# A graph network of four layers: the GAT node phase replaced by default rows beside the edge products and finished rows in the sums

**Profile.** The page is one execution under the profiler, slowest core; times in us unless marked ns, Lnnn a source line. Parts: engine busy times, 40 slices in busy tenths (PEclk is TensorE's granted clock), DMA queues, the critical chain, the costliest instruction groups (busy, mean ns, idle before and its releaser), DMA issues. The chain is left out here.

```text
span 2618.5 us, 41440 instructions
## 1 busy us (share of the span) xinstructions
PE 2184.1 (83%) x10580; PEld 1697.7 (65%) x10580; DVE 1637.1 (63%) x4478; ACT 1192.1 (46%) x2587; POOL 1209.4 (46%) x1030
## 2 busy tenths in 40 slices
PE   4469949996999996996999949977567589999775
PEld 3347738885888884774777738866222178888664
DVE  8758849996322323553799944459799932222397
ACT  3123338897222222332799933324477732222255
POOL 3545326775454442001788735510799622222075
PEclk8679979998999997998999969988899889999855
DMA  2153347775555554114699743423799831112153
GB/s 92 7 170 125 109 150 229 243 246 199 175 174 175 175 172 139 57 60 147 187 265 267 223 144 115 118 91 136 259 357 368 320 121 56 56 60 61 59 178 142
DMA packets 212729, 420.76 MB, mean 161 GB/s; under 512 B 47100, under 2 KB 48860, under 8 KB 211872
## 3 DMA queue, kind: packets, MB, share of 16 engines
q1 hardware_dynamic: 156960, 275.05, 30.7%
q0 software_dynamic: 55680, 144.72, 19.2%
HBM read 284.28 MB, written 148.32 MB: 165 GB/s over the span
## 5 line engine op out<-in xcount | busy, mean ns | idle before, releaser
L642 POOL DMA_INDIRECT qkv_xo<-x_d,other_idx x80 | 76.2, 952 | 442.9 <-PE qkv_ps_tk L631 414.9
L1370 DVE TENSOR_TENSOR qkv_prod<-qkv_ps_k,qkv_q 128x512 f32<-128x512 f32 x80 | 55.3, 692 | 313.0 <-PE qkv_ps_k L624 313.0
L1867 POOL DMA_INDIRECT ffn_x<-edge_out_d,place x80 | 125.8, 1573 | 238.8 <-DMA ffn_x<-x_d 225.2
L1411 ACT ACTIVATE values<-qkv_ps_v 128x512 f32 (+1 forms) x80 | 47.8, 598 | 392.6 <-PE qkv_ps_v L624 392.6
L1057 PE MATMUL agg_ps_r<-agg_v,agg_sel 128*128 128x256 f32 x320 | 132.6, 556 | 52.1 <-DVE agg_a L1192 27.2
L642 POOL DMA_INDIRECT res_g<-edge_out_d,place x80 | 109.9, 1374 | 142.7 <-DMA res_shift<-in_gat_b 127.2
L1359 DVE TENSOR_TENSOR qkv_x_o_lo<-qkv_ps_to,qkv_x_o_hi 128x512 fp32r<-128x512 f32 x80 | 55.3, 691 | 178.2 <-ACT qkv_x_o_hi L1399 178.2
L1604 PE MATMUL res_ps_y<-res_x,packed 128*128 128x512 f32 x160 | 92.4, 660 | 80.5 <-DMA res_x<-x_d 41.1
L942 ACT ACTIVATE agg_hi<-agg_ps_t 128x512 fp32r<-128x512 f32 x80 | 47.9, 599 | 226.7 <-PE agg_ps_t L631 226.7
L1661 POOL TENSOR_TENSOR sage_y<-sage_x,sage_half 128x512 f32<-128x512 f32 x80 | 103.7, 1296 | 84.8 <-ACT sage_z L696 66.3
L456 POOL DMA_INDIRECT table_d<-pay,slot x80 | 105.8, 1323 | 62.9 <-issue 62.9
(11 more groups left out here) (350 smaller groups left out, 7113.9 us busy)
## 6 DMA issues: line engine op xcount, KB each, us to landing
edge_out_d<-agg_o SPq DMA_DIRECT2D x80, 256.0 KB, 2.0
sage_x<-in_x SPq DMA_DIRECT2D x80, 256.0 KB, 3.2
x_d<-sage_z SPq DMA_DIRECT2D x80, 256.0 KB
qkv_nodes<-x_d SPq DMA_DIRECT2D x80, 256.0 KB, 2.9
xb_d<-qkv_nodes SPq DMA_DIRECT2D x80, 256.0 KB, 2.6
ffn_x<-x_d SPq DMA_DIRECT2D x80, 256.0 KB, 4.5
ffn_xb<-xb_d SPq DMA_DIRECT2D x80, 256.0 KB, 3.6
x_d<-ffn_z SPq DMA_DIRECT2D x80, 256.0 KB, 4.2
```

Source lines behind the costliest of these rows:

```text
L642: nc.gpsimd.indirect_dma_start(out=out, out_offset=None, in_=table, in_offset=bass.IndirectOffsetOnAxis(ap=idx[:, t.m:t.m + 1], axis=0)).t ...
L1370: nc.vector.tensor_tensor(prod[:, b, :], ps_k[:], q[:, b, :], ALU.mult).then_inc(k_read, 1)
L1867: nc.gpsimd.indirect_dma_start(out=x[:, r, :], out_offset=None, in_=s.edge_out, in_offset=bass.IndirectOffsetOnAxis(ap=order.place[:, t.m: ...
```

**Old kernel.**

- time, median of 3 (lowest to highest): 2621.41 us (2620.12 to 2621.57)
- the profiled execution: time, span: 2620.34 us, 2618.5 us
- busy share: PE, VectorE (DVE), ScalarE (ACT), GpSimd (POOL): 83%, 63%, 46%, 46%
- gat2: first to last score matmul: 1564.8 to 1739.6 us
- gat2 from 1600 us on: one gather of other rows, of key rows on POOL: 965 ns, 951 ns
- res2: 80 gathers of sums on POOL, one: 109.9 us, 1374 ns
- feed-forward phase, slices of 65.5 us from 1309 to 1506 us: DVE busy: 9, 9, 9 tenths

**Computes.**

```python
h = (x @ W.T).reshape(n, 8, 64)
e = leaky_relu(dot(h[src], a_src) + dot(h[dst], a_dst)) * (1 + et_emb[edge_type]) * edge_weight
e_max = zeros.at[dst].max(e);  e = exp(e - e_max[dst]);  e_sum = zeros.at[dst].add(e)
out = zeros.at[dst].add(h[src] * (e / (e_sum[dst] + 1e-10)))      # zero for a node without incoming edges
out = out + x
out = (out - mean) / sqrt(var + eps) * ln_gamma + ln_beta          # end of the layer
x = layernorm(x + out)                                             # between the layers
# fourth layer: attention over the edges by src, a node without outgoing edges gets 0
x = layernorm(x + attention(x))
```

**Patch.**

- `node_gat` is dropped. In gat2, a `DefaultRows` object walks over the 80 node tiles, two beside each of the 40 edge tiles: it makes for every node the row that it would have with a zero sum, and stores it. The first norm's mean and standard deviation are not measured there: x has mean zero, and its variance is kept by the feed-forward phase in a new array `s.var` (one more small copy per node tile).
- `weighted_sums` becomes `gat_rows`: for each of the 40 row tiles it also gathers x, adds it on TensorE, does both layer norms, and scatters the rows over the defaults, by destination.
- The output's default (`z4`) is made in qkv3 by a `NormedCopy` object, two node tiles beside each edge tile: load, two statistics, two aggregates, one root, one reciprocal, one shift, two scalings, store.

```diff
-def scatter_rows(nc, pool, t, idx, source, made, table, done):
+def scatter_rows(nc, pool, t, idx, source, made, table, done, last=None):
...
-                                 in_=source[:, b, :], in_offset=None).then_inc(done[b], 16)
+                                 in_=source[:, b, :], in_offset=None, bounds_check=last, oob_is_err=last is None).then_inc(done[b], 16)
...
-def weighted_sums(nc, s, order, name, values, weights, keys, small=0.0):
...
+def gat_rows(nc, s, order, name, values, weights, keys, table, out, affine, small):
...
+        @f.block.gpsimd
+        def _(pool):
+            def step(t):
+                t2, t7 = t.back(2), t.back(7)
+                if t.exists(ET):
+                    r = t.slot(8)
...
+                    gather(nc, t, order.key_idx, table, xk[:, r, :], gathered[r])
+                if t2.exists(ET):
...
+                    nc.gpsimd.tensor_tensor(xb[:, t2.slot(4), :], xk[:, t2.slot(8), :], shift[:], ALU.add).then_inc(xb_done, 1)
+                if t7.exists(ET):
+                    scatter_rows(nc, pool, t7, order.final_idx, z, z_done, out, scattered, last=N - 1)
...
+        @f.block.vector
+        def _(dve):
+            def step(t):
+                t2, t3, t4, t5, t6 = (t.back(k) for k in (2, 3, 4, 5, 6))
+                if t.exists(ET):
+                    sums.scale(dve, t)
+                    sums.select(dve, t)
...
+                if t2.exists(ET):
+                    dve.wait_ge(sums.summed_z, t2.m + 1)
...
+                    nc.vector.tensor_scalar(rz[:, t2.slot(4), H:2 * H], sums.ps_z[t2.slot(2)][:, 0:H], small, None, ALU.add).then_inc(z_added, 1)
+                if t3.exists(ET):
+                    dve.wait_ge(y_done, t3.m + 1)
+                    n1.chunk(dve, t3, ps_y[t3.slot(2)][:])
+                if t2.exists(ET):
+                    dve.wait_ge(z_added, t2.m + 1)
+                    nc.vector.reciprocal(rz[:, t2.slot(4), 0:H], rz[:, t2.slot(4), H:2 * H]).then_inc(rz_done, 1)
+                if t3.exists(ET):
+                    n1.moments(dve, t3)
+                if t2.exists(ET):
+                    r = t2.slot(4)
+                    dve.wait_ge(rz_done, t2.m + 1)
+                    if t2.reuses(2):
+                        dve.wait_ge(y_done, t2.m - 1)
...
+                    nc.vector.tensor_tensor(
+                        a[:, t2.slot(2), :].rearrange("p (b h d) -> p b h d", b=2, d=DH), sums.sum_heads(t2),
+                        rz[:, r, 0:H].rearrange("p (b h) -> p b h", b=2).unsqueeze(3).to_broadcast([P, 2, H // 2, DH]), ALU.mult).then_inc(a_done, 1)
+                if t3.exists(ET):
+                    dve.wait_ge(n1.stats_done, 2 * t3.m + 2)
+                    nc.vector.scalar_tensor_tensor(centred[:, t3.slot(2), :], ps_y[t3.slot(2)][:], n1.mv[:, t3.slot(4), 0:1], gain[:],
+                                                   ALU.subtract, ALU.mult).then_inc(centred_done, 1)
+                if t4.exists(ET):
+                    n1.invert(dve, t4)
+                if t5.exists(ET):
+                    dve.wait_ge(y2_done, t5.m + 1)
+                    n2.chunk(dve, t5, y2[:, t5.slot(4), :])
+                if t4.exists(ET):
+                    dve.wait_ge(centred_done, t4.m + 1)
+                    dve.wait_ge(n1.scale_done, t4.m + 1)
+                    dve.wait_ge(xb_done, t4.m + 1)
+                    if t4.reuses(4):
+                        dve.wait_ge(z_done, t4.m - 3)
+                    nc.vector.scalar_tensor_tensor(y2[:, t4.slot(4), :], centred[:, t4.slot(2), :], n1.rs[:, t4.slot(4), 0:1],
+                                                   xb[:, t4.slot(4), :], ALU.mult, ALU.add).then_inc(y2_done, 1)
+                if t6.exists(ET):
+                    n2.invert(dve, t6)
+                if t5.exists(ET):
+                    n2.moments(dve, t5)
+                if t6.exists(ET):
+                    n2.shift(dve, t6)
+            tiles(dve, ET, 6, step, U)
+        @f.block.scalar
+        def _(act):
...
+            def step(t):
+                t3, t5, t6 = (t.back(k) for k in (3, 5, 6))
+                if t.exists(ET) and not (t.known() and t.m == 0):
+                    sums.carry(act, t)
+                if t6.exists(ET):
+                    b = t6.slot(4)
...
+                    n2.apply(act, t6, z[:, b, :], y2[:, t6.slot(4), :]).then_inc(z_done, 1)
+                if t3.exists(ET):
+                    n1.root(act, t3)
+                if t5.exists(ET):
+                    n2.root(act, t5)
+            tiles(act, ET, 6, step, U)
+        @f.block.tensor
+        def _(pe):
+            def step(t):
+                if t.exists(ET):
+                    sums.sums(pe, t, (a_done, lambda n: n), (a_done, lambda n: n))
+                t = t.back(2)
+                if t.exists(ET):
+                    pe.wait_ge(a_done, t.m + 1)
+                    pe.wait_ge(gathered[t.slot(8)], 16 * t.turn(8) + 16)
+                    if t.reuses(2):
+                        pe.wait_ge(centred_done, t.m - 1)
+                    add_tiles(pe, s, ps_y[t.slot(2)][:], (xk[:, t.slot(8), :], a[:, t.slot(2), :])).then_inc(y_done, 1)
+            tiles(pe, ET, 2, step, U)
...
+class DefaultRows:
...
+    def prepare(self, pool, t):
+        a, b = self.pair(t)
+        tt = self.nc.gpsimd.tensor_tensor
...
+        tt(self.scaled[:, t.slot(2), :], self.x[:, a.slot(4), :], self.gain[:], ALU.mult).then_inc(self.made, 1)
+        for n in (a, b):
+            pool.wait_ge(self.loaded[n.slot(4)], 16 * n.turn(4) + 16)
...
+            tt(self.y[:, n.slot(8), :], self.x[:, n.slot(4), :], self.shift[:], ALU.add).then_inc(self.made, 1)
...
+    def own_gain(self, dve, t):
+        n = self.pair(t)[1]
+        dve.wait_ge(self.loaded[n.slot(4)], 16 * n.turn(4) + 16)
+        if t.reuses(1):
+            dve.wait_ge(self.combined, 2 * t.m)
+        self.nc.vector.scalar_tensor_tensor(self.own[:], self.x[:, n.slot(4), :], self.r[:, bass.ds(n.m, 1)], self.gain[:],
+                                            ALU.mult, ALU.mult).then_inc(self.own_done, 1)
+    def combine(self, dve, t, j):
+        n = self.pair(t)[j]
+        here = self.y[:, n.slot(8), :]
+        dve.wait_ge(self.made, 3 * t.m + 2 + j)
+        if j == 0:
+            self.nc.vector.scalar_tensor_tensor(here, self.scaled[:, t.slot(2), :], self.r[:, bass.ds(n.m, 1)], here,
+                                                ALU.mult, ALU.add).then_inc(self.combined, 1)
+        else:
+            dve.wait_ge(self.own_done, t.m + 1)
+            self.nc.vector.tensor_tensor(here, self.own[:], here, ALU.add).then_inc(self.combined, 1)
...
+def edge_products(nc, s, order, name, table, w_other, w_key, values, scores, dots=None, gain=None, shifted=None, normed=None, defaults=None):
...
+        copies = NormedCopy(nc, f, s, table, normed) if normed is not None else None
+        rest_rows = DefaultRows(nc, f, s, table, *defaults) if defaults is not None else None
+        LAG = 3 if copies else 2 if rest_rows else 1
...
                 gather(nc, t, order.key_idx, table, xk[:, r, :], g_key[r])
+                if rest_rows:
+                    rest_rows.prepare(pool, t)
...
+                scaled, now, before = t.back(2), t, t.back(1)
+                if rest_rows and t.known() and t.m == 0:
+                    rest_rows.ratios(dve)
+                if rest_rows and now.exists(ET):
+                    rest_rows.own_gain(dve, now)
+                    rest_rows.combine(dve, now, 0)
+                if copies and t.exists(ET):
+                    copies.moments(dve, t)
+                if copies and scaled.exists(ET):
+                    copies.scale(dve, scaled)
                 t = t.back(1)
                 if t.exists(ET):
                     b = t.slot(2)
...
                         v3 = prod[:, b, :].rearrange("p (h d) -> p h d", d=DH)
                         dve.wait_ge(v_read, t.m + 1)
                         nc.vector.tensor_tensor(prod[:, b, :], values[:, bass.ts(t.m, D)], arow[:], ALU.mult).then_inc(multiplied, 1)
+                        if rest_rows and now.exists(ET):
+                            rest_rows.combine(dve, now, 1)
                         dve.wait_ge(multiplied, t.m + 1)
                         nc.vector.tensor_reduce(part_s[:, b, :], v3, X, ALU.add).then_inc(reduced, 1)
+                        if rest_rows and now.exists(ET):
+                            rest_rows.chunk(dve, now, 0)
                         dve.wait_ge(reduced, t.m + 1)
                         dve.wait_ge(s_done, t.m + 1)
                         nc.vector.tensor_tensor(out, ps_s[:, 0:H], part_s[:, b, :], ALU.add).then_inc(s_read, 1)
-            tiles(dve, ET, 1, step)
+                elif rest_rows and now.exists(ET):
+                    rest_rows.combine(dve, now, 1)
+                    rest_rows.chunk(dve, now, 0)
+                if rest_rows and now.exists(ET):
+                    rest_rows.chunk(dve, now, 1)
```

(168 more changed lines are left out.)

227 lines of the change are left out of this document (85 added, 142 removed).

**Estimate beforehand.** The prediction took GpSimd to bound the changed edge products and a loop over TensorE the sums. Terms -252 + 100 + 148 + 15 + 5 gave +16 us: 2637 us, range 2575 to 2695 us.

**Outcome.** Change in run time: +5.1%.

The change makes the kernel slower: 2755.59 us, median of 4 runs (2751.85 to 2760.24), beside 2621.49 us before (2620.12 to 2622.14). The ratio is 1.0513, 95% interval 1.0495 to 1.0531. Its profiled execution took 2756.5 us, with a span of 2754.5 us.

A forecast was written before the change was run, and what follows sets the result against it.

The forecast's parts named there:

- The node phase, 252 us less: Dropped node phase, from about 1840 to 2092 us: removes 252 us for 80 tiles, some 2.9 us each.
- The edge products, 100 us more, from 6.9 us per step on GpSimd: gat2: added default rows make GpSimd the bound, 6.9 us per step against about 4.4 us of TensorE; 100 us more.
- The sums, 148 us more, from a loop of 5.3 us: Row-tile sums: a loop over TensorE raises the step from 1.9 to 5.3 us; with fill and drain 148 us more.
- VectorE's own 4.8 us: Row-tile sums: 1.91 us per step now plus 2.9 us of node-tile operations, together 4.8 us on VectorE.
- The copied variance, 15 us more: Feed-forward phase, VectorE nearly always busy: the variance copy adds 0.2 us for each of 80 tiles, 15 us more.
- the last layer, 5 us more: Last layer's edge products: the normed copy fits into VectorE's idle time, 5 us more for the drain.
- The faster side: Strongest way to faster: gathers stay at 0.95 us, GpSimd's step 6.3 us, sums at 4.8 us; about 2593 us.

**Why the prediction was wrong.**

The forecast was 16 us more; measured were 134 us more. The direction was right, the size of the added work was not.

The main cause of the measured outcome: the work of the dropped node phase cost more where it was put than it had cost alone. The stretch that lost the node phase became 234 us shorter; the edge products became 170.5 us longer and the sums 175 us longer. In the edge products a ring of waits through in-order queues, and VectorE held up while GpSimd reads SBUF, set the step together; in the sums a loop over TensorE and the same hold-up did. With a node tile's store put two places later in its queue and GpSimd's three operations in the edge products replaced by constant fills, the kernel took 2687.5 us instead of 2755.6; with TensorE doing the residual products before the sums and GpSimd's addition in the finished rows replaced by constant fills, 2699.9 us. Added, these gains are 68 + 56 = 124 us, close to the 119 us by which the forecast fell short; no run had all four edits, the fills leave work out, and the closeness is in part chance, as the new order also removes a loop that the forecast had counted in.

- **The node phase, 252 us less.** Right in kind: its stretch fell by 234 us, with the longer drain of the finished rows in it.
- **The edge products, 100 us more, from 6.9 us per step on GpSimd.** This is the step that failed. It was 8.85 us. Busy times of single engines were summed, GpSimd's to 6.9 us and VectorE's to 5.3 to 5.8 us; measured, they were busy for 6.5 us and 7.5 us of each step, and neither fills it. Two things were left out. First, VectorE's operations with two tiles in SBUF end only when GpSimd has stopped reading: the score product took 1509 ns on average instead of 692. With constant fills for GpSimd's operations it took 693 ns, and VectorE was busy for 5.2 us per step. Second, the in-order queues close a ring: gathers, transposes, ScalarE, store, the load behind the store, GpSimd's addition, the next gathers but one, 17.5 us for two steps. The later store alone brought the step to 8.64 us, the fills alone to 8.02, both to 7.10. That lies near the 6.9 us that were forecast without either, but GpSimd was then busy for only 127 of 160 us, and loads waited for VectorE to free their buffers for 149 of 260 us, so that GpSimd's own occupancy sets the step is not shown.
- **The sums, 148 us more, from a loop of 5.3 us** (a divided tile, TensorE's sums and residual products, the statistics, the next divided tile). The loop was right, its size was not: 6.40 us, and 175 us between first and last divided sum. Sums and residual products took 1.8 and 3.0 us in the step read, not 1.4 and 2.0. TensorE had been idle for 2.02 us before them, and from 2083.10 to 2085.00 us, when the first two products took 2.05 us, its granted clock was 0.50; the node phase's products had run at 0.95 to 0.97. VectorE's own 4.8 us were about right: with the residual products before the sums and constant fills for GpSimd's addition, the step was 4.98 us. With the new order alone it was 6.04, and the second residual operation took 2.0 us, against 0.74 beside fills; with the fills alone it was 6.37.
- **The copied variance, 15 us more, and the last layer, 5 us more.** Measured: 12 us in the feed-forward phase, 5.2 us behind the last layer's edge products.
- **The faster side**, gathers staying at 0.95 us and sums at 4.8 us: gathers in the edge products came to 1.06 and 1.15 us, and the sums ran at 6.40.

The Trainium skill, page "SBUF — State Buffer", section "SBUF: two separate sides", states that VectorE and GpSimd share one pair of SBUF ports as an exclusive lock, and that a VectorE operation with two SBUF inputs takes part in it only against a GpSimd operation that reads SBUF. By that rule constant fills on GpSimd, which read nothing, should free VectorE, and the traces agree: the score product took 692 ns before, 1509 ns on average beside GpSimd's multiplication and additions, 693 ns beside fills.

**What to carry to other kernels.**

Before moving elementwise work beside another stage, list which VectorE operations there read two SBUF tiles while GpSimd reads too: here such an operation of 0.69 us took 2.86 us beside two GpSimd operations, and one on two columns up to 3.2 us. Then follow each in-order queue once round: a load behind a store that waits for an engine that waits for gathers that wait for that load is a ring, and its turn divided by the steps it spans is a floor. Where two such limits stand side by side, undo both in one run: here the two edits gave 8 and 31 us apart, and 68 us together.

**What the runs showed of the hardware that was not expected.**

- The hold-up is not shared evenly and not limited to one operation: the score product took up to 3.6 us, lasting over two GpSimd operations in a row (2.86 us beside 1.28 and 1.27), and an operation on two columns up to 3.2 us, while GpSimd's additions rose only from 1.28 to 1.33 us on average.
- By the records, VectorE is held up even where it began first: with TensorE doing the residual products of the finished rows before the sums, VectorE's second residual operation began at 2069.30 us, 0.25 us before GpSimd's addition, and took 2.08 us, against 0.74 beside fills.
- GpSimd's constant fills of 128x512 (527 ns) did not hold VectorE up at all in its score product: 693 ns.
- In the finished rows TensorE, waiting for a divided tile for about 2 us in each step, had a granted clock of 0.80 over the stretch, and a residual product that adds x took 971 ns on average where the node phase's took 660. In one step two of these took 2.05 us at a granted clock of 0.50, the lower level of 1.2 GHz, and the two right after them 1.12 us at 0.94.
